# One list orders all steps of an 8-core Mamba, attention and FFN kernel: all 726 steps in another order

### What does this kernel compute?

```python
for i in range(2):                                    # two Mamba layers, tokens in tiles of 128
    h = layernorm(x); xc, z = split(h @ in_w)
    xc = silu(conv4(xc) + cb)
    dt, B, C = split(xc @ xp_w); dt = softplus(dt @ dtp_w + dtp_b)
    h_t = exp(dt * A) * h_(t-1) + dt * xc * B         # 512 channels x 16 states
    x = x + ((h_t . C + xc * D) * silu(z)) @ out_w
x = layernorm(x0 + layernorm(x))
x = layernorm(x + attention(x, ctx, mask))            # 16 heads of 16
x = layernorm(x + bit_linear(silu(dwconv3(bit_linear(x, w1))), w2))   # 8-bit x, ternary w
```

### What was edited?

Nothing but the list and the tuple of tables changes: the same 726 steps stand in another order, but for one more table load (14 instead of 13). In the visits 1 to 3 `softplus` stands nearer to the end of the visit before; before, visit 0's exponentials waited until both `silus(1)` and `softplus(1)` were through, and now the exponential table is loaded between them. `quantise_weights` 1 and 2 of the first FFN weight go from visit 0 to visit 1.

```diff
 MAGIC = 1.5 * 2.0 ** 23
 SILU = "silu_and_others"
-TABLES = (SILU, SOFTPLUS, EXP) * VISITS + (SILU,)
...
-    ("statistics", 1), ("sort_heads",), ("copy_x", 0, 1), ("table", 0), ("convolve", 0, 0), ("convolve", 0, 1),
-    ("root", 1), ("clear_values",), ("sum_weights", 0), ("silus", 0), ("project_rows", 0), ("table", 1),
-    ("copy_rows", 0), ("project_dt", 0), ("turn_rows", 0), ("spread_rows", 0), ("softplus", 0), ("table", 2),
...
-    ("unit_decay", 0, 6), ("invert_mean", 0), ("weigh", 0, 0), ("quantise_weights", 0, 0), ("unit_decay", 0, 7),
-    ("unit_input", 0, 6), ("unit_input", 0, 7), ("add_unit", 0, 0), ("copy_x", 1, 0), ("scan", 0, 5),
-    ("add_unit", 0, 1), ("copy_x", 1, 1), ("unit_decay", 0, 8), ("quantise_weights", 0, 1), ("unit_input", 0, 9),
-    ("unit_decay", 0, 9), ("convolve", 1, 0), ("convolve", 1, 1), ("scan", 0, 6), ("table", 3),
-    ("quantise_weights", 0, 2), ("weigh", 0, 4), ("add_unit", 0, 2), ("silus", 1), ("project_rows", 1),
-    ("weigh", 0, 3), ("silu_z", 0), ("scan", 0, 7), ("unit_input", 0, 8), ("copy_rows", 1), ("weigh", 0, 5),
-    ("table", 4), ("project_dt", 1), ("scan", 0, 8), ("unit_input", 0, 10), ("add_unit", 0, 3), ("softplus", 1),
-    ("scan", 0, 9), ("add_unit", 0, 4), ("table", 5), ("first_exponents", 1), ("turn_rows", 1), ("add_unit", 0, 5),
...
-    ("add_unit", 1, 4), ("convolve", 2, 0), ("convolve", 2, 1), ("table", 6), ("weigh", 1, 7), ("silus", 2),
-    ("carry_over", 1, 3), ("project_rows", 2), ("add_carry", 1, 10), ("unit_input", 1, 12), ("scan", 1, 10),
-    ("silu_z", 1), ("add_unit", 1, 5), ("copy_rows", 2), ("project_dt", 2), ("table", 7), ("weigh", 1, 6),
-    ("unit_input", 1, 13), ("weigh", 1, 8), ("turn_rows", 2), ("unit_input", 1, 11), ("softplus", 2),
-    ("add_carry", 1, 12), ("add_carry", 1, 13), ("table", 8), ("scale_x", 2), ("add_unit", 1, 6), ("b_diagonals", 2),
...
-    ("add_unit", 2, 6), ("unit_input", 2, 13), ("scan", 2, 12), ("table", 9), ("weigh", 2, 8), ("weigh", 2, 7),
-    ("scan", 2, 13), ("silus", 3), ("unit_input", 2, 15), ("project_rows", 3), ("weigh", 2, 11), ("add_unit", 2, 7),
-    ("weigh", 2, 9), ("copy_rows", 3), ("add_unit", 2, 8), ("silu_z", 2), ("project_dt", 3), ("silu_z", 3),
-    ("weigh", 2, 10), ("table", 10), ("add_unit", 2, 9), ("add_unit", 2, 10), ("weigh", 2, 12), ("softplus", 3),
-    ("add_unit", 2, 11), ("table", 11), ("turn_rows", 3), ("spread_rows", 3), ("first_exponents", 3),
...
-    ("scores", 0, 3), ("gate", 3), ("maximum", 0, 6), ("turn_gated", 3), ("weigh_values", 0, 2), ("sum_weights", 1),
...
-    ("quantise_weights", 1, 2), ("weigh_values", 1, 1), ("copy_recip_rows", 1), ("table", 12), ("silu_first", 0),
...
+    ("table", 0), ("silus", 0), ("normalise", 1), ("project_rows", 0), ("copy_rows", 0), ("project_dt", 0),
+    ("table", 1), ("softplus", 0), ("scale_x", 0), ("turn_rows", 0), ("turn_dtx", 0), ("mask_off",), ("table", 2),
+    ("copy_dtxT", 0), ("spread_rows", 0), ("b_diagonals", 0), ("unit_decay", 0, 0), ("turn_x", 1), ("copy_spread", 0),
...
+    ("quantise_weights", 0, 0), ("add_unit", 0, 0), ("unit_decay", 0, 9), ("unit_input", 0, 6), ("weigh", 0, 3),
+    ("add_unit", 0, 1), ("scan", 0, 6), ("add_unit", 0, 2), ("weigh", 0, 4), ("add_unit", 0, 3), ("table", 3),
+    ("silus", 1), ("scan", 0, 7), ("unit_input", 0, 8), ("weigh", 0, 5), ("silu_z", 0), ("project_rows", 1),
+    ("weigh", 0, 6), ("scan", 0, 8), ("unit_input", 0, 10), ("add_unit", 0, 4), ("add_unit", 0, 5), ("table", 4),
+    ("copy_rows", 1), ("scan", 0, 9), ("unit_decay", 0, 10), ("add_unit", 0, 6), ("weigh", 0, 7), ("turn_rows", 1),
...
+    ("project_dt", 1), ("weigh", 0, 10), ("project_z", 1), ("scan", 0, 13), ("table", 5), ("softplus", 1),
+    ("b_diagonals", 1), ("weigh", 0, 12), ("scale_x", 1), ("first_exponents", 1), ("weigh", 0, 11),
+    ("unit_input", 0, 15), ("table", 6), ("unit_decay", 0, 14), ("turn_dtx", 1), ("copy_z", 1), ("add_unit", 0, 10),
...
+    ("unit_input", 1, 12), ("add_unit", 1, 5), ("quantise_weights", 0, 1), ("unit_input", 1, 13), ("table", 7),
+    ("silus", 2), ("quantise_weights", 0, 2), ("project_rows", 2), ("silu_z", 1), ("add_carry", 1, 12),
+    ("add_carry", 1, 13), ("weigh", 1, 7), ("add_unit", 1, 6), ("weigh", 1, 8), ("copy_rows", 2), ("project_dt", 2),
+    ("scan", 1, 12), ("weigh", 1, 9), ("add_unit", 1, 7), ("table", 8), ("softplus", 2), ("turn_rows", 2),
+    ("add_unit", 1, 8), ("weigh", 1, 10), ("scale_x", 2), ("add_unit", 1, 9), ("b_diagonals", 2),
+    ("unit_input", 1, 14), ("weigh", 1, 12), ("table", 9), ("unit_decay", 1, 13), ("weigh", 1, 11), ("turn_dtx", 2),
...
+    ("scan", 2, 12), ("table", 10), ("silus", 3), ("add_unit", 2, 7), ("project_rows", 3), ("weigh", 2, 10),
+    ("weigh", 2, 11), ("silu_z", 2), ("silu_z", 3), ("add_unit", 2, 8), ("copy_rows", 3), ("unit_input", 2, 13),
+    ("project_dt", 3), ("spread_rows", 3), ("unit_input", 2, 15), ("scan", 2, 13), ("table", 11), ("softplus", 3),
+    ("turn_rows", 3), ("add_unit", 2, 9), ("scale_x", 3), ("first_exponents", 3), ("add_unit", 2, 10),
+    ("weigh", 2, 12), ("copy_spread", 3), ("unit_input", 2, 14), ("table", 12), ("unit_decay", 2, 14),
...
+    ("add_unit", 3, 15), ("exps", 0, 5), ("turn_probs", 0, 4), ("gate", 3), ("sum_weights", 1), ("copy_probs", 0, 4),
...
+    ("project_o", 1), ("tap_first", 0), ("add_o", 1), ("tap_first", 1), ("root_2", 1), ("table", 13),
...
```

More of the change, by code:

```diff
@@ L102 @@
[L102 to L106, removed]
@@ L117 @@
[L117 to L121, removed]
@@ L122 @@
[L122 to L136, removed]
@@ L147 @@
[L147 to L160, removed]
-    ("unit_input", 2, 12), ("scan", 2, 11), ("add_unit", 2, 4), ("unit_decay", 2, 13), ("add_unit", 2, 5),
@@ L167 @@
-    ("b_diagonals", 3), ("weigh", 2, 13), ("add_unit", 2, 12), ("unit_decay", 2, 14), ("copy_spread", 3),
-    ("unit_input", 2, 14), ("scale_x", 3), ("first_decays", 3), ("unit_decay", 2, 15), ("add_unit", 2, 13),
-    ("carry_over", 3, 0), ("scan", 2, 14), ("turn_dtx", 3), ("unit_input", 3, 1), ("copy_dtxT", 3), ("scan", 2, 15),
-    ("unit_decay", 3, 0), ("unit_input", 3, 0), ("add_carry", 3, 1), ("weigh", 2, 14), ("weigh", 2, 15),
-    ("unit_decay", 3, 1), ("scan", 3, 0), ("add_unit", 2, 14), ("offset_x", 1), ("add_unit", 2, 15),
@@ L172 @@
-    ("unit_decay", 3, 2), ("unit_input", 3, 2), ("gate", 2), ("unit_decay", 3, 3), ("scan", 3, 1), ("turn_gated", 2),
-    ("unit_input", 3, 3), ("add_carry", 3, 2), ("scan", 3, 2), ("copy_gated", 2), ("unit_input", 3, 4),
-    ("unit_decay", 3, 4), ("project_out", 2), ("scan", 3, 3), ("carry_over", 3, 1), ("unit_decay", 3, 5),
-    ("weigh", 3, 1), ("weigh", 3, 0), ("add_out", 2), ("unit_decay", 3, 6), ("unit_input", 3, 6), ("weigh", 3, 2),
-    ("statistics_f", 0), ("skip", 3), ("norm_f", 0), ("root_f", 0), ("norm_f_add", 0), ("add_unit", 3, 0),
@@ L182 @@
-    ("add_unit", 3, 4), ("maximum", 0, 1), ("exps", 0, 0), ("add_carry", 3, 7), ("add_carry", 3, 9), ("scan", 3, 7),
-    ("weigh", 3, 5), ("exps", 0, 1), ("turn_probs", 0, 0), ("weigh", 3, 6), ("copy_probs", 0, 0),
-    ("unit_input", 3, 10), ("turn_probs", 0, 1), ("scan", 3, 8), ("unit_input", 3, 11), ("copy_probs", 0, 1),
-    ("unit_decay", 3, 10), ("add_carry", 3, 10), ("scan", 3, 9), ("weigh", 3, 7), ("scores", 0, 1),
-    ("unit_decay", 3, 11), ("scan", 3, 10), ("unit_input", 3, 12), ("add_unit", 3, 5), ("unit_decay", 3, 12),
@@ L187 @@
-    ("maximum", 0, 2), ("add_unit", 3, 6), ("unit_input", 3, 13), ("add_unit", 3, 7), ("weigh", 3, 8), ("exps", 0, 2),
-    ("maximum", 0, 3), ("add_unit", 3, 8), ("add_carry", 3, 12), ("add_carry", 3, 13), ("scan", 3, 11),
-    ("weigh_values", 0, 0), ("weigh", 3, 9), ("exps", 0, 3), ("turn_probs", 0, 2), ("unit_decay", 3, 13),
-    ("scan", 3, 12), ("weigh", 3, 10), ("turn_probs", 0, 3), ("unit_input", 3, 14), ("copy_probs", 0, 2),
-    ("weigh", 3, 11), ("add_bias", 0), ("copy_probs", 0, 3), ("scan", 3, 13), ("add_unit", 3, 9),
@@ L192 @@
-    ("unit_decay", 3, 14), ("unit_input", 3, 15), ("scores", 0, 2), ("unit_decay", 3, 15), ("scan", 3, 14),
-    ("add_carry", 3, 15), ("weigh", 3, 12), ("add_unit", 3, 10), ("add_unit", 3, 11), ("maximum", 0, 4),
-    ("weigh", 3, 13), ("weigh_values", 0, 1), ("maximum", 0, 5), ("exps", 0, 4), ("scan", 3, 15), ("add_unit", 3, 12),
-    ("exps", 0, 5), ("turn_probs", 0, 4), ("weigh", 3, 14), ("add_unit", 3, 13), ("weigh", 3, 15),
-    ("copy_probs", 0, 4), ("turn_probs", 0, 5), ("add_unit", 3, 14), ("copy_probs", 0, 5), ("add_unit", 3, 15),
@@ new lines @@
+    ("unit_decay", 0, 1), ("unit_input", 0, 0), ("sort_heads",), ("unit_input", 0, 1), ("project_keys",),
+    ("scan", 0, 0), ("unit_decay", 0, 2), ("unit_input", 0, 2), ("scan", 0, 1), ("unit_decay", 0, 3),
+    ("project_values",), ("scan", 0, 2), ("unit_decay", 0, 4), ("unit_input", 0, 4), ("project_z", 0),
+    ("copy_values",), ("unit_input", 0, 5), ("copy_keys",), ("unit_input", 0, 3), ("copy_hT", 1), ("copy_z", 0),
```

(81 more changed lines are left out.)

90 lines of the change are left out of this document (44 added, 46 removed).

### Where does the old version spend its time?

One profiled execution on the slowest core, in us unless ns is written; L12 is line 12 of the kernel. 1 busy time (PEld: TensorE's weight loads), 2 busy tenths in 40 slices (PEclk: granted clock), 3 DMA queues, 4 the chain that ended last, 5 costly groups with the idle time before them and its releaser, 6 DMA issues.

```text
span 212.8 us, 4355 instructions; the slowest of 8 cores (209.3 to 212.8 us)
## 1 busy us (share of the span) xinstructions
PE 178.9 (84%) x1530; PEld 133.5 (63%) x1530; DVE 161.5 (76%) x266; ACT 148.8 (70%) x444; POOL 124.4 (58%) x161
## 2 busy tenths in 40 slices
...
GB/s 128 258 291 112 194 270 317 259 110 145 252 124 0 3 5 161 163 0 0 3 1 81 195 2 3 0 0 3 0 0 0 3 0 3 3 3 0 3 0 49
DMA packets 8153, 16.72 MB, mean 79 GB/s; under 512 B 786, under 2 KB 5666, under 8 KB 7620
## 3 DMA queue, kind: packets, MB, share of 16 engines
...
## 4 chain that ended last, share of the span: by engine, by line
PE 43%; DVE 17%; ACT 12%; issue 10%; POOL 9%; DMA 8%; POOLq 0%; ACTq 0%; DVEq 0%
PE y_ps L902 7%; POOL u_sb L1841 4%; DVE state L1448 4%; ACT d_ps L1290 3%; PE u_ps L881 3%; DMA b_rows<-bc_rows_dram 3%; DMA w_in<-in_w_in 3%; DMA bc_rows_dram<-low_rows 3%; POOL weighted L1865 2%; DVE u_ps L1448 2%; PE bank L805 2%; PE bank L833 2%; PE u_ps L731 2%; ACT c_rows L1337 2%; PE bank L928 2%
## 5 line engine op out<-in xcount | busy, mean ns | idle before, releaser
L1841 POOL TENSOR_TENSOR u_sb<-dtx,b_rows 128x512 f32<-128x512 f32 x40 | 51.9, 1305 | 17.4 <-DVE b_rows L1425 9.4
L1865 POOL TENSOR_TENSOR weighted<-state,c_rows 128x512 f32<-128x512 f32 x40 | 51.4, 1298 | 7.8 <-PE y_ps L902 4.3
L1448 DVE TENSOR_TENSOR_SCAN state<-d_ps,u_sb 128x512 f32<-128x512 f32 x40 | 48.0, 1210 | 5.0 <-POOL u_sb L1853 3.4
L1290 ACT ACTIVATE d_ps<-dt,negA 128x127 f32<-128x127 f32 x160 | 48.6, 356 | 1.8 <-DVE state L1448 1.7
L902 PE MATMUL y_ps<-ident,weighted 128*128 128x128 f32 x256 | 38.1, 287 | 3.8 <-POOL weighted L1865 2.4
L902 PEld LDWEIGHTS y_ps<-ident,weighted 128*128 128x128 f32 x256 | 30.2, 147 | 9.3 <-POOL weighted L1865 4.6
L1879 POOL TENSOR_TENSOR ln_rstd<-ln_var,minus_half 128x1 f32<-128x1 f32 x8 | 4.9, 616 | 50.6 <-DVE ln_var L1533 50.6
L1448 DVE TENSOR_TENSOR_SCAN u_ps<-decay,u_ps 128x512 f32<-128x512 f32 x24 | 29.2, 1216 | 2.5 <-ACT decay L1290 1.9
L1290 ACT ACTIVATE decay<-dt,negA 128x127 f32<-128x127 f32 x96 | 30.4, 391 | 0.0
L881 PE MATMUL u_ps<-b_diag,dtxT 128*128 128x256 f32 x96 | 25.7, 390 | 3.6 <-DVE weighted L1462 2.9
L881 PEld LDWEIGHTS u_ps<-b_diag,dtxT 128*128 128x128 f32 x96 | 16.6, 190 | 8.4 <-DVE weighted L1462 3.7
...
## 6 DMA issues: line engine op xcount, KB each, us to landing
c_rows<-bc_rows_dram SPq DMA_DIRECT2D x4, 1024.0 KB, 10.7
state<-in_ffn_w SPq DMA_DIRECT2D x2, 1024.0 KB, 13.0
b_rows<-bc_rows_dram SPq DMA_DIRECT2D x2, 640.0 KB, 6.8
...
```

The source lines that it names most:

```text
L1290: a = nc.scalar.activation(hold(g)[0][:, e, n, 1:], dt[v % 2][:, chunk(s) + e, 1:], ACT.Exp, scale=negA[layer(v)][:, chunk(s) + e, k:k + 1])
L1448: nc.vector.tensor_tensor_scan(into, decays, u, 0.0, ALU.mult, ALU.add).then_inc(scanned, 1)
L1841: nc.gpsimd.tensor_tensor(u_sb[g % INPUTS][:, :, :, :], dtx[v % 2][:, chunk(s):chunk(s) + 2, :].unsqueeze(2).to_broadcast([P, 2, 2, W]), b ...
L1865: nc.gpsimd.tensor_tensor(weighted[g % RING][:, :, :, :], state[:, slot(s), :, :].rearrange("p (e n) l -> p e n l", e=2), c_rows[v % 2][:, ...
```

### How long did it take before?

| | us |
|---|---|
| time, median of 3 (all: 215.74, 221.81, 214.99) | 215.74 |
| profiled execution, its own time | 214.48 |
| its span, slowest core (all cores 209.3 to 212.8) | 212.8 |
| busy: TensorE / VectorE / ScalarE / GpSimd | 178.9 / 161.5 / 148.8 / 124.4 |
| chain that ended last: TensorE, VectorE, ScalarE | 43%, 17%, 12% |
| chain: issue, GpSimd, DMA | 10%, 9%, 8% |
| ScalarE table loads, 13, mean of one | 1.283 |
| busy in 50 to 75 us: TensorE / VectorE / ScalarE / GpSimd | 19.8 / 21.2 / 21.1 / 23.6 |
| busy in 100 to 125 us, the same | 21.2 / 17.7 / 21.5 / 20.1 |

### What was expected?

No single engine was taken to bound the Mamba visits; handovers lose the time. Terms -2.9, -1.5, -0.8, -1.0, +1.3 and +2.0 sum to -2.9: 215.7 to 212.8 us, range 208.5 to 218.5.

### Did it help?

Run time went up by 5.2%.

The kernel went from 215.51 us (median of 10, 213.33 to 222.56) to 225.78 us (median of 10, 224.99 to 227.7). That is 10.3 us slower, and the fastest execution after is slower than the slowest before. The ratio is 1.052, 95% interval [1.044, 1.060]; it leaves out slow executions, those in which one die ran over 1% longer than the other at a lower clock or which took over 1.5% more than the fastest of their kernel. In each of the 13 recorded executions after, at least three cores had a mean granted clock under 0.85, so that low clock is part of the number.

The account below looks back on a forecast made before the run.

Parts of the forecast that it names:

- no single engine bounds a visit: Mamba visits: in a visit's 30 us all four engines are busy 80 to 90%; what is lost are handovers.
- Gap at 75 us: VectorE's 2.93 us wait for GpSimd's scan carry, closed by the two quantisation steps moved there and buffered scans: -2.9 us.
- the weight load's delay: 1 MB load queued in visit 1 ahead of visit 2's rows; 4 us delay against about 2 us slack: +2.0 us.
- The strongest way to the other side: Weight load holds visit 2's row store and load back in full, other gaps only move: about 218.5 us.
- Taking 2.4 us of VectorE work out of visit 0: Visit 0: VectorE is relieved, but visit 1 cannot start before its B rows land at 53.4 us: at most -0.8 us.
- The second gap: VectorE's 4.35 us at 116 us, as TensorE reached the turned rows late; a third counted as gained: -1.5 us.
- The late absolute sum: Second FFN weight's absolute sum, now right behind the last gate, where VectorE waits anyway: an estimated -1.0 us.
- the table load: One more table load in the new order, counted as a cost: +1.3 us.
- the clock alone explains the 10.3 us: Rival when the quantisation steps went back into visit 0: time stays within 1 us of 225.8; no chance given.
- the weight load hides: Rival for late quantisation in the kernel before: 1 MB load hides behind visit 1, within 1 us; no chance given.

Follow-up runs that it names:

- The joined order: The kernel after the change, with all steps up to visit 0's z projection (about the first 28 us) as in the kernel before; 218.26 us, ratio 1.021.

### Why was the prediction wrong?

The forecast was 212.8 us, the measurement 225.78. The main cause of the slowdown is TensorE's clock: with the new order the granted clock was 0.81 on at least four of the eight cores (from 26 to 29 us on in the profiled execution), where the cores of the profiled execution before kept 1.0 but for short stretches. TensorE's busy time on the slowest core rose from 178.9 to 200.5 us; on two cores that kept the full clock it was 181 us. The price is seen on a chip where the kernel before lost its clock as well: there the change cost only 2.7 us (222.18 to 224.89), so some 7.6 of the 10.3 us came with the clock. And the kernel before, unchanged, took 214.4 us on a chip where it kept its clock and 222.2 and 222.7 us on two where it did not.

The second cause is the place of the two quantisation steps, and the weight load that hangs on them: with only these put back into visit 0 the new order took 219.5 us, 6.3 us less than 225.78 and 5.4 less than the 224.89 of the new order on another chip. Neither pair was measured on one chip; the one pair that was, with the first 28 us as before the change, gives 218.26 against 216.64 us, only 1.6, as there the steps in visit 0 held that visit back. The rest of the new order gives back about 3 us: 219.5 against 222.2 to 222.7 us, on different chips and with the slowest core at the low clock in each. These parts are differences of the same few times, so that they add up to the whole is no check of them; each is good to about 1 us.

Step by step:

- That no single engine bounds a visit, and that the change moves handovers, so that durations can be summed. This is the step that failed: the sum had no term for TensorE's clock, and that term was some 7.6 us. All durations came from one execution at a clock near 1.0, and the forecast took the clock for given. The range of 208.5 to 218.5 us held no way in which TensorE itself slows. The shares behind the step were misread too: in the two stretches of 25 us the engines were busy for 71 to 94%, not for 80 to 90%.
- Gap at 75 us closed by the quantisation, -2.9, and the weight load's delay, +2.0. Together -0.9 was forecast; moving the steps cost 5.4 to 6.3 us in the new order by the comparisons across chips, 1.6 us with the old first 28 us, and 3.15 us in the kernel before. The gap itself did close: in the trace after no core's VectorE waits for over 1 us between 60 and 88 us, where each had waited 2.9 us. What was mis-sized is the +2.0 of the load. Its mechanism was named rightly: the store of the rows landed in 5.1 to 6.3 us in place of 1.6. The size was not. I took 2 of the 4 us for slack that the old order had. The new one put GpSimd's other work earlier, so it stood idle for 4.65 us, TensorE for 5.46 us, and in this idle time the clock fell to half. Scans 33 to 36 took 8.2 us on a core that otherwise had the full clock, and 5.2 us with the two steps put back. With the rows late but no half clock in that stretch (one core of the new order with the old first 28 us) they took 7.2 us, so the late rows account for most of it and the half clock for about 1 us. The strongest way to the other side, 218.5 us, was this one, and full-clock cores ended at 215.6 to 215.8, about 5 us above those before; so this part lay within the range.
- Taking 2.4 us of VectorE work out of visit 0 gives at most 0.8, since visit 1 waits for its B rows. Held: in the old order it gave nothing (scan 17 starts 40.0 us after the store of visit 0's rows, and 39.9 before).
- The second gap, VectorE's 4.35 us at 116 us, of which a third was counted, -1.5. It was read on core 2, the only core whose clock was at half from 110 to 117 us; on the other seven the same gap was 2.08 us, as on core 3:

```profile
113.79 0.95 DVE L1417 TENSOR_TENSOR b_diag<-ident,bank 128x768 f32<-128x768 f32 x1 [2.08 <-PE bank L826]
```

So over half of the gap on core 2 came with the half clock, which the forecast took for TensorE's order. In the trace after, this gap is gone on every core.
- The late absolute sum, -1.0, and the table load, +1.3. Not measured one by one. In the new order with the old first 28 us and the quantisation put back, the absolute sum did move up to right behind the gate, but TensorE had attention work in front of the last projection: on core 7, at the full clock, the last gate started at 152.3 us against 155.0 before, 2.7 us earlier, and the addition behind it only 1.0 us earlier.
- What the new order won in the visits and lost again was not foreseen. With the old first 28 us and the quantisation put back, on core 7, scan 56 started 5.7 us earlier than before (133.8 against 139.5 us), scan 63 3.1, and the end came only 0.8 us earlier (210.3 against 211.1). Of each of these 1.9 us are chance, as that core reached the store of visit 0's rows 1.9 us earlier, by the same steps; counted from that store the end came 1.1 us later than before. Of the 2.6 us lost between scans 56 and 63, 2.0 went to the half clock that followed TensorE's idle 2.8 us in front of the attention's input: twelve matmuls of zeros there brought the core from 210.3 to 208.3 us. The other 2.3 us went after the last scan, 1.7 of them between the last gate and the addition behind it.

Why the clock falls is shown in part. On one chip the new order with the quantisation put back lost it in 6 of 6 executions, and in 0 of 4 with the old first 28 us; the new order with the old first 28 us alone lost it in 0 of 4, and the kernel before in 0 of 7. So on that chip the start decided. What in it does is open. An unbroken TensorE alone doesn't do it: with the old first 28 us it was busy for 14.39 of the 15 us from 10 to 25 us, and after the change for 14.43. Dropping six zero matmuls, or giving TensorE alone its old sequence, changed nothing, but both ran on chips where the kernel before lost its clock as well. The joined order also paused for 1.5 us at 27 to 32 us, which may have taken part; against it speak that the kernel before kept its clock on that chip without such a pause, and that in every trace with the low clock it fell by 28.8 us, before that pause began on most cores. Two rivals were tested. That the clock alone explains the 10.3 us is refuted: about 6 us went with the quantisation. That the weight load hides holds in the old order and not in the new one: in the kernel before GpSimd waited for at most 1.7 us, and the 3.15 us came from VectorE's work and a half clock.
